# Inverting the dispatch permutation of a Mamba and mixture-of-experts layer: one-hots in batches of eight, shared by VectorE and ScalarE

**Profile.** The page is one execution under the profiler, slowest core; times in us unless marked ns, Lnnn a source line. Parts: engine busy times, 40 slices in busy tenths (PEclk is TensorE's granted clock), DMA queues, the critical chain, the costliest instruction groups (busy, mean ns, idle before and its releaser), DMA issues.

```text
span 2444.4 us, 43999 instructions
## 1 busy us (share of the span) xinstructions
PE 2179.0 (89%) x13930; PEld 1886.5 (77%) x13930; DVE 2329.7 (95%) x3081; ACT 1541.3 (63%) x3210; POOL 2026.2 (83%) x1610
## 2 busy tenths in 40 slices
PE   4977779999999999999999999999999999998666
PEld 3875568888888888888888888888888888887554
DVE  7789889999999999999999999999999999999988
ACT  4750466666766766666667667676666667666554
POOL 3340499999999999999999999999999999998864
PEclk7858779999999999999999999999999999999876
DMA  6326026566555666665666656565666655562552
GB/s 215 110 71 204 19 74 188 159 176 177 166 172 168 185 178 171 175 177 164 172 172 186 180 169 172 173 170 168 175 188 169 180 165 179 163 179 55 104 94 45
DMA packets 271368, 379.19 MB, mean 155 GB/s; under 512 B 21492, under 2 KB 166772, under 8 KB 271140
## 3 DMA queue, kind: packets, MB, share of 16 engines
q1 hardware_dynamic: 240564, 332.52, 43.8%
q0 software_dynamic: 28400, 43.67, 10.7%
q10 hardware_dynamic: 2176, 0.18, 0.1%
HBM read 332.59 MB, written 51.84 MB: 157 GB/s over the span
## 4 chain that ended last, share of the span: by engine, by line
DVE 35%; PE 31%; issue 14%; POOL 12%; ACT 5%; DMA 1%; DVEq 0%; POOLq 0%; ACTq 0%
DVE h L1188 8%; PE HT L1419 7%; DVE yT L1205 6%; DVE W L1188 6%; DVE W L1205 5%; POOL W L567 4%; PE G L1462 4%; POOL h L567 3%; DVE h L1193 3%; PE G L1474 3%; PE G L1446 2%; PE FB L1370 2%; PE FA L1370 2%; PE FB L1337 2%; PE FA L1337 2%
## 5 line engine op out<-in xcount | busy, mean ns | idle before, releaser
L1188 DVE TENSOR_TENSOR_SCAN W<-DA,carry,W 128x512 f32<-128x512 f32 x448 | 571.4, 1276 | 28.1 <-ACT DA L858 28.1
L1188 DVE TENSOR_TENSOR_SCAN h<-DA,carry,h 128x512 f32<-128x512 f32 x448 | 570.2, 1275 | 3.8 <-ACT DA L858 1.5
L1419 PE MATMUL HT<-ident,h 128*128 128x128 f32 x2304 | 385.7, 297 | 123.9 <-DVE W L1205 67.3
L1419 PEld LDWEIGHTS HT<-ident,h 128*128 128x128 f32 x2304 | 284.5, 152 | 194.9 <-issue 182.6
L1205 DVE SCALAR_TENSOR_TENSOR yT<-HT,cT,yT 128x512 f32<-128x512 f32 x480 | 350.1, 729 | 2.4 <-PE HT L1419 2.4
L1205 DVE SCALAR_TENSOR_TENSOR W<-HT,cT,W 128x512 f32<-128x512 f32 x480 | 349.8, 729 | 1.1 <-PE HT L1419 1.0
L567 POOL TENSOR_TENSOR W<-du,bbc 128x512 f32<-128x512 f32 x224 | 296.5, 1556 | 45.6 <-ACT tmpB L836 22.8
L567 POOL TENSOR_TENSOR W<-W,bbc 128x512 f32<-128x512 f32 x224 | 294.9, 1533 | 45.1 <-ACT tmpB L836 23.7
L858 ACT ACTIVATE DA<-delta,alog 128x512 f32<-128x512 f32 x448 | 303.3, 685 | 29.8 <-DVE W L1188 24.2
L567 POOL TENSOR_TENSOR h<-W,bbc 128x512 f32<-128x512 f32 x224 | 310.5, 1414 | 9.2 <-issue 3.7
L858 ACT ACTIVATE DA<-W,alog 128x512 f32<-128x512 f32 x448 | 303.0, 685 | 19.8 <-DVE W L1188 16.9
(11 more groups left out here) (224 smaller groups left out, 4344.8 us busy)
## 6 DMA issues: line engine op xcount, KB each, us to landing
W<-in_w_T_dram SPq DMA_DIRECT2D x405, 512.0 KB
bbc<-b_dram SPq DMA_DIRECT2D x256, 256.0 KB
xraw<-in_x_dram SPq DMA_DIRECT2D x64, 256.0 KB, 3.6
xn_dram<-W SPq DMA_DIRECT2D x8, 1032.0 KB, 13.5
W<-in_x_dram SPq DMA_DIRECT2D x32, 256.0 KB, 6.3
moe_dram<-fill SPq DMA_DIRECT2D x32, 256.0 KB, 3.6
out_dram<-tmpA SPq DMA_DIRECT2D x32, 256.0 KB
out_dram<-moe_dram POOLq DMA_DIRECT2D x31, 256.0 KB, 4.2
```

The lines of the kernel that those rows point to most:

```text
L1188: i = dve.tensor_tensor_scan(h(g), DA[:, g % 2, :], h(g), carry[:, b, s, k:k + 1], ALU.mult, ALU.add)
L1419: i = pe.transpose(HT[:, g % 2, c * P:(c + 1) * P], src, ident[:, :])
```

**Old kernel.**

| What | Value |
|---|---|
| time of the profiled execution | 2446.11 us |
| its span | 2444.4 us |
| VectorE busy | 2329.7 us (95%) |
| TensorE busy | 2179.0 us (89%) |
| GpSimd busy | 2026.2 us (83%) |
| ScalarE busy | 1541.3 us (63%) |
| mean granted TensorE clock | 0.942 |
| chain that ended last | VectorE 35%, TensorE 31%, issue 14%, GpSimd 12%, ScalarE 5% |
| routing on VectorE, `route` and `place` | 159.5 to 196.8 us |
| `invert` on VectorE, with the seven operations behind it | 196.8 to 258.0 us |
| the expert matmuls of L1462, 128 columns each, 2160 instructions | 263.8 us busy |
| weights of the first tiles, issued | from 210.9 us |
| ScalarE, end of its work for unit 36 | 174.97 us |

**Reference program.**

```python
xn = _layernorm(x)
out = x + mamba(xn, ...) + moe(xn, gate_w, w1, w2, w3)

def moe(x, ...):                       # T = 8192 tokens, E = 8 experts
    logits = x @ gate_w.T
    mult, sel = _sparse_mixer_top2(logits, 0.01)      # two experts and two weights per token
    dense_w = zeros((T, E)).at[rows, sel].set(mult)
    h1, h3 = einsum('th,eih->eti', x, w1), einsum('th,eih->eti', x, w3)
    y = einsum('eti,ehi->eth', silu(h1) * h3, w2)
    return einsum('eth,te->th', y, dense_w)
```

**Change tried.** VectorE's `invert` goes in 16 batches of eight columns. In each, ScalarE makes the lane one-hots of four columns as `relu(1 - |lane - lo|)`: four operations for the absolute value, each 128x128 with the negated `lo` as bias, and one 128x512 operation for the rest. VectorE makes the other four lane one-hots in one `tensor_tensor` with broadcast operands. The eight tile one-hots stay eight operations of VectorE. The ring has 16 places. `place` gets one more small operation, which negates `lo`, ahead of the semaphore that ScalarE and the weight loads wait for. ScalarE's part stands in its program right behind the exponential of the routing, at unit 35.

```diff
-    ONEHOTS = 8
+    ONEHOTS = 16
+    BATCH_Q = 8
+    BY_ACT = 4
...
+            def lows():
+                act.wait_ge(s_slot, 1)
+                for b in range(2 * TILES // BATCH_Q):
+                    at, q = b * BATCH_Q % ONEHOTS, b * BATCH_Q
+                    wait(act, s_oha, b)
+                    for j in range(BY_ACT):
+                        act.activation(away[:, j, :], its[:, 0:P], ACT.Abs, bias=minus_lo[:, q + j:q + j + 1]).then_inc(s_away, 1)
+                    wait(act, s_inv, q + BY_ACT - ONEHOTS)
+                    act.wait_ge(s_away, BY_ACT * (b + 1))
+                    act.activation(oh_lo[:, at:at + BY_ACT, :], away[:, :, :], ACT.Relu, scale=-1.0, bias=1.0).then_inc(s_oha, 1)
...
                 if g == ROUTE:
                     route_exp()
+                    lows()
...
-                dve.tensor_scalar(eid[:, :], scratch[3][:, 0:SLOTTED], float(E - 1), None, ALU.min).then_inc(s_slot, 1)
+                link(dve.tensor_scalar(eid[:, :], scratch[3][:, 0:SLOTTED], float(E - 1), None, ALU.min))
+                dve.wait_ge(s_route, done)
+                dve.tensor_scalar(minus_lo, lo, -1.0, None, ALU.mult).then_inc(s_slot, 1)
 
             def invert():
 
-                for q in range(2 * TILES):
-                    wait(dve, s_inv, q - ONEHOTS + 1)
-                    dve.tensor_scalar(onehot[:, q % ONEHOTS, 0:P], its[:, 0:P], lo[:, q:q + 1], None,
-                                      ALU.is_equal).then_inc(s_oh, 1)
-                    dve.tensor_scalar(onehot[:, q % ONEHOTS, P:P + SLOTTED], its, hi[:, q:q + 1], tokv[:, q:q + 1],
-                                      ALU.is_equal, ALU.mult).then_inc(s_oh, 1)
+                for b in range(2 * TILES // BATCH_Q):
+                    at, q = b * BATCH_Q % ONEHOTS, b * BATCH_Q
+                    wait(dve, s_inv, q + BATCH_Q - ONEHOTS)
+                    mine = [P, BATCH_Q - BY_ACT, P]
+                    dve.tensor_tensor(oh_lo[:, at + BY_ACT:at + BATCH_Q, :], its[:, 0:P].unsqueeze(1).to_broadcast(mine),
+                                      lo[:, q + BY_ACT:q + BATCH_Q].unsqueeze(2).to_broadcast(mine),
+                                      ALU.is_equal).then_inc(s_ohl, 1)
+                    for j in range(BATCH_Q):
+                        dve.tensor_scalar(oh_hi[:, at + j, :], its, hi[:, q + j:q + j + 1], tokv[:, q + j:q + j + 1],
+                                          ALU.is_equal, ALU.mult).then_inc(s_oh, 1)
...
                 for q in range(2 * TILES):
-                    pe.wait_ge(s_oh, 2 * q + 2)
-                    pe.matmul(INV, onehot[:, q % ONEHOTS, 0:P], onehot[:, q % ONEHOTS, P:P + SLOTTED],
+                    pe.wait_ge(s_oh, q + 1)
+                    if q % BATCH_Q == 0:
+                        pe.wait_ge(s_oha, q // BATCH_Q + 1)
+                    if q % BATCH_Q == BY_ACT:
+                        pe.wait_ge(s_ohl, q // BATCH_Q + 1)
+                    pe.matmul(INV, oh_lo[:, q % ONEHOTS, :], oh_hi[:, q % ONEHOTS, :],
                               start=(q == 0), stop=(q == 2 * TILES - 1)).then_inc(s_inv, 1)
```

More of the change, by code:

```diff
@@ L175, in build @@
          s_route, s_tot, s_cnt, s_slot, s_oh, s_xtr, s_xtT, s_h1, s_h3, s_th, s_a2, s_ha,
-         s_y2, s_yo, s_sc, s_mz, s_add, s_gate, s_iota, s_inv, s_gt, s_ix, s_idx, s_nw, s_bias, s_seed, s_y0, s_sy, s_made, s_nrmv, s_moe) = [sem(n) for n in """
+         s_y2, s_yo, s_sc, s_mz, s_add, s_gate, s_iota, s_inv, s_gt, s_ix, s_idx, s_nw, s_bias, s_seed, s_y0, s_sy, s_made, s_nrmv, s_moe, s_ohl, s_oha, s_away) = [sem(n) for n in """
             s_par s_prep s_id s_x s_xres s_xn s_oacc s_tr s_xT s_xsmm s_zmm s_xs s_halo s_conv s_tu
@@ L181, in build @@
             s_route s_tot s_cnt s_slot s_oh s_xtr s_xtT s_h1 s_h3 s_th s_a2 s_ha
-            s_y2 s_yo s_sc s_mz s_add s_gate s_iota s_inv s_gt s_ix s_idx s_nw s_bias s_seed s_y0 s_sy s_made s_nrmv s_moe""".split()]
+            s_y2 s_yo s_sc s_mz s_add s_gate s_iota s_inv s_gt s_ix s_idx s_nw s_bias s_seed s_y0 s_sy s_made s_nrmv s_moe s_ohl s_oha s_away""".split()]
         s_w = [sem(f"s_w{i}") for i in range(WSLOTS)]
@@ L194, in build @@
         gate = scratch[1][:, 0:2 * TILES]
-        onehot = W[:, part + 4 * 1024:part + 4 * 1024 + ONEHOTS * (P + SLOTTED)].rearrange("p (r c) -> p r c", r=ONEHOTS)
+        at_oh = part + 2 * 1024 + 256
+        oh_lo = W[:, at_oh:at_oh + ONEHOTS * P].rearrange("p (r c) -> p r c", r=ONEHOTS)
+        at_oh += ONEHOTS * P
+        oh_hi = W[:, at_oh:at_oh + ONEHOTS * SLOTTED].rearrange("p (r c) -> p r c", r=ONEHOTS)
+        at_oh += ONEHOTS * SLOTTED
+        away = W[:, at_oh:at_oh + BY_ACT * P].rearrange("p (r c) -> p r c", r=BY_ACT)
+        minus_lo = W[:, at_oh + BY_ACT * P:at_oh + BY_ACT * P + 2 * TILES]
         hi, lo, tokv = [scratch[1][:, at:at + 2 * TILES] for at in (128, 256, 384)]
```

**Effect.** Change in run time: -0.59%.

| What | Before | After |
|---|---|---|
| median time, four runs each | 2444.9 us | 2429.95 us |
| all runs | 2440.27 to 2446.41 us | 2426.09 to 2431.77 us |
| ratio of the times, 95% interval | | 0.9941 [0.993, 0.9953] |
| span of the profiled execution | 2444.4 us | 2424.3 us |
| VectorE busy | 2329.7 us | 2314.7 us |

A forecast was written before the change was run, and what follows sets the result against it. VectorE was taken to bound the inversion and so the whole: 0.96 us saved a batch, 15.3 us in 16 batches, against about 2 us at the start, sum 13.3 us. Forecast 2431 us, between 2426 and 2439.

The forecast's parts named there:

- VectorE sets the pace: In the inversion, 196.8 to 255.3 us, VectorE never waits and everything behind it stands still, ScalarE for 84.36 us.
- The price of a batch: VectorE's eight columns in the inversion: 2.69 us instead of 3.65, 0.96 less, 15.3 us in 16 batches.
- The milder miss: VectorE's tile one-hots behind one another take their full 0.34 us; only 5 us of gain left; no separate chance given.
- ScalarE keeps up: ScalarE's share of a batch in the inversion takes about 2.0 us, under VectorE's 2.69.
- The feared table loads: ScalarE loads a table, 1.28 us, at each function change: 4.4 us a batch, ending at 2456 us; no separate chance given.
- TensorE keeps up: TensorE in the inversion needs about 0.26 us a column at full clock, 2.1 us a batch, under 2.69.
- The price of the start: About 2 us against the gain: negation, TensorE's first wait for ScalarE, its slow clock at the start, perhaps a full ring.
- the sum: Net gain for the whole kernel: 15.3 us from 16 batches against about 2 us at the start, 13.3 us.
- The shorter block shortens the whole: Later jobs are placed by unit, VectorE is 95% busy: a shorter inversion shortens the whole by the same amount.
- ScalarE's leftovers of unit 36: Some 3.5 us of ScalarE work move behind its last batch, free about 20 columns before the end, and stay hidden.

**Why the prediction was right.**

The main cause of the 14.95 us: VectorE sets the pace of the inversion, and its time for eight columns of pairs fell from 3.65 to 2.69 us, since half of the lane one-hots moved to ScalarE, which had stood idle, and VectorE makes its own four of a batch in one operation. In 16 batches that is 15.4 us. The block from the first one-hot to the first scan behind it took 46.50 us instead of 61.10, and the 2176 us of work behind it did not give the gain back.

Point by point:

- **VectorE sets the pace, and nothing else in the block does.** Before the change it had no idle time between one-hots. With the ring doubled to 16 and nothing else of weight it still had none; the block stayed at 61.09 us and the kernel at 2444.96 us. So neither the ring nor TensorE was in its way.
- **The price of a batch.** Forecast were 8 x 0.26 us for the tile one-hots and 0.61 for the wide operation, 2.69 us together; the trace has 2.69. For the kernel before, the prediction wrote 8 x 0.46 = 3.65, though that product is 3.68; the trace gives 3.65, as the 128 pairs of one-hots took 58.4 us from start to start. That tile one-hots behind one another keep their 0.26 us was the softest term, since before the change a lane one-hot stood between each two: eight of them took 2.17 us, which is 7 x 0.26 and one full duration of 0.35. The milder miss that the prediction named, 0.34 us each, did not come. The 5 us of gain that it gave for that case left out its own 2 us for the start; with them it would have been 3.
- **What brings the gain.** With VectorE alone making all eight lane one-hots in one operation the block took 54.20 us, 6.9 less than before. With ScalarE making four and VectorE making its four still singly it took 49.03, 12.1 less. The work that moves to the idle engine is the larger part; putting VectorE's own four into one operation adds 2.5. The two parts do not add up, as the first counts the batching of eight and the whole change only that of four. That batching saves little has a reason in the rows: four lane one-hots with a scalar operand take 4 x 0.195 = 0.78 us from start to start, and the wide operation for the same four takes 0.61 (its full duration is 0.688). The Trainium skill, on the page "VectorE: DVE Perf Modes", in its section on the TRN2 errata, gives (N+151)/0.96 ns for an fp32 `tensor_tensor` add, 691 measured for 512 columns; worked out from it as an estimate, 1024 columns take 1224. The traces agree for the compare used here, with 688 and 1222 ns.
- **ScalarE keeps up.** Forecast were about 2.0 us a batch; it took 1.97 and waited 7.2 us in all for free places. How near that limit is was shown by giving ScalarE all eight: it then needed 3.63 us a batch, VectorE waited 1.46 us in each, the block took 62.26 us and the kernel 2445.4, as long as before the change.
- **The feared table loads.** The strongest way to a slower kernel that the prediction named, 2456 us, needed a table load at each change between ScalarE's two functions. The block has none: ScalarE's first four operations (absolute value) end at 193.17 us and the wide one (relu) starts at 193.19. The Trainium skill, on the page "ScalarE: Activation LUTs", in the section on table sets, says that cheap functions such as relu and abs are in every set. The trace agrees as far as it goes, with no load in the block.
- **TensorE keeps up.** Forecast were 0.26 us a column at full clock. With ScalarE making all eight, when TensorE finds its operands ready and its granted clock is 1.00, eight columns took 2.09 us, 0.26 each.
- **The price of the start.** Against the gain the prediction set about 2 us, for the negation, TensorE's first wait for ScalarE and its slow clock at the start. That was the mis-sized term: the negation cost 0.33 us, and VectorE met a full ring once, for 0.75 us, behind a TensorE that started 2.2 us after it and at a granted clock of 0.50. That is 1.1 us in all; the runs do not part the late start from the slow clock. Without the negation's 0.33 the block gives 14.6 us, with it 14.3, where the sum said 13.3. The 2431 us forecast and the 2429.95 measured differ by that and by the scatter of the runs.
- **The shorter block shortens the whole.** From the first scan behind the block to the last addition of a state VectorE took 2176.55 us before and 2176.18 after. Six traces with blocks between 46.5 and 62.3 us have 2173.9 to 2176.6 us for it, in no order of the block. ScalarE's leftovers of unit 36 (the work that the prediction saw move behind its last batch) end at 233.9 us, 4.4 us ahead of the first scan, and stay hidden, as forecast.

One caution goes with the traces. The two profiled executions differ by 20 us, and reading that as the gain would have been wrong by 5 us, which lie ahead of the block.

**What to carry to other kernels.**

Where one engine makes operands back to back and another one stands idle beside it, share the making between them and let neither become much slower than the other. Here 2.69 us on VectorE and 1.97 on ScalarE gave 15 us, and moving the rest as well (3.63 on ScalarE) took it all back. Where the best split lies was not tried: as an estimate from what four and eight columns took on each engine, five of eight on ScalarE would take it about 2.4 us a batch and leave VectorE about 2.6, which would gain some 2 us more. Price the hand-over by start-to-start distances of neighbouring instructions, not by their durations: 0.20 and 0.26 us here against 0.28 and 0.35. And cut two traces at the same landmarks before comparing them, so that what lies ahead of the change is not put down to it.

**What the runs showed of the hardware.**

The six traces show two beginnings of the kernel, 5 us apart, and the way the one-hots are made does not decide between them. In the traces of before and of three experiments the block began between 196.5 and 196.9 us, in those of after and of the longer ring at 191.8 and 192.3. The difference arises between 65 and 95 us; TensorE is busy without a break from 55 to 80 us. The same window in the trace of before, in that of the longer ring and in that of after (columns as above):

```profile
65.00:80.00 15.00, 15.00 (x71) 14.73 (x70) 11.26 (x18) 10.10 (x24) 4.99 (x4) 0.50 0.32 107
```

```profile
65.00:80.00 15.00, 15.00 (x95) 14.72 (x94) 12.62 (x21) 11.15 (x27) 6.34 (x6) 0.72 0.34 108
```

```profile
65.00:80.00 15.00, 15.00 (x94) 14.65 (x93) 12.50 (x20) 11.11 (x27) 6.90 (x6) 0.74 0.33 106
```

In the first the granted clock stays at 0.50, that is 1.2 GHz, through the whole window, though TensorE is never idle; in the other two it rises to 2.4 GHz within it, and TensorE gets 95 and 94 instructions done instead of 71. The other three traces with a late block have 0.50 there too. So the later rise of the clock goes with a block that begins 5 us later, and its moment differs between kernels that do the same there. The 22 runs of before spread over 2440.25 to 2447.43 us; what decides between the two beginnings in a run was not tried.

Right behind the block the same thing is seen on a small scale. TensorE pauses for 4.21 us, while the index is made and the first scan runs, in both traces. Towards the end of the pause the clock falls to 0.50, in the kernel before until about 263.5 us and in the changed one until about 247. From the first scan behind the block to the next one that waits for ScalarE's exponential the kernel before took 8.70 us (257.92 to 266.62), and the changed one 9.85 (238.27 to 248.12). The first of these rows is of before and the second of after:

```profile
257.90:269.90 12.00, 7.46 (x32) 4.59 (x32) 9.09 (x16) 5.80 (x15) 2.49 (x2) 0.86 0.11 25
```

```profile
238.30:251.40 13.10, 9.33 (x32) 5.94 (x32) 9.04 (x16) 5.81 (x15) 2.50 (x2) 0.70 0.13 37
```

The lower clock goes with 1.15 us more for the same 32 instructions of TensorE. The longer ring alone shows a slow clock there as well (0.50 from 255 to 261 us), so the slow clock there does not need the change.
